# The last stage of a graph-attention and expert kernel: software-pipelined rows, routing in five rounds, results scattered from the slots

### What does this kernel compute?

```python
# x (6250, 256), 100000 edges sorted by dst; 3 x transformer_conv (8 heads of 32)
def transformer_conv(x, src, dst, edge_attr, p, heads, d):
    ...
    out = jax.ops.segment_sum(w[:, :, None] * vj, dst, num_segments=n)   # w: softmax over the edges of a node
    xr = x @ p['Wskip'] + p['bskip']
    beta = jax.nn.sigmoid(jnp.concatenate([out, xr, out - xr], axis=-1) @ p['Wbeta'])
    return beta * xr + (1.0 - beta) * out
x = x + gnn(layernorm(x))          # three transformer_convs in a row
# then 8 experts, one per token, capacity C = 977 rows each:
def ffn(h, gate_w, gate_b, w1, b1, w2, b2):        # h = layernorm(x)
    probs = softmax(h @ gate_w + gate_b)
    idx = argmax(probs); prb = probs[idx]
    one_hot = jax.nn.one_hot(idx, E)
    pos = (jnp.cumsum(one_hot, axis=0) * one_hot).sum(-1) - 1
    kept = pos < C
    buf = zeros((E, C, D)).at[idx, where(kept, pos, C)].set(h, mode='drop')
    hmid = relu(einsum('ecd,edf->ecf', buf, w1) + b1[:, None, :])      # F = 1024
    ybuf = einsum('ecf,efd->ecd', hmid, w2) + b2[:, None, :]
    return nan_to_num(ybuf[idx, minimum(pos, C - 1)] * (prb * kept)[:, None])
return x + ffn(...)
```

### Which lines change?

VectorE's work on a pair becomes `slot(p)`: the attention of pair p and the residual and norm of pair p-1 alternate, instruction by instruction, and the logits of pair p-2 are taken in the same slot. ScalarE and TensorE have unrolled loops to match. Each round of five pairs (ten blocks) is routed as soon as its logits are there, with a running count carried over, and its rows are scattered straight from SBUF. A slot now has 514 words: normalised row, residual row, token number, gate weight. The row loop also stores the residual to the output; while the experts run, VectorE finishes each tile of slots and GpSimd scatters it to the output rows by token number. Empty slots carry a number out of bounds and write nothing. The slots are filled with zeros, and then with that number, ahead of the first projection and behind it. The diff shows the new lines; most lines that go are left out.

```diff
+RW = 2 * D + 2
+AT_TOK, AT_WGT = 2 * D, 2 * D + 1
+NOWHERE = 1 << 20
...
+    slots_dram = dram("slots_dram", (EXPERTS * CAPP, RW))
...
             def slots(m, r):
...
+                if not isinstance(m, int):
+                    for i in range(4):
+                        sp.wait_ge(o_st[i], m * (4 * 16) + (r * 32 - 32))
+                sp.dma_start(xs[r], slots_dram[ds(m * (2 * CAPP) + r * CAPP, CAPP), :]
                              .rearrange("(t p) d -> p t d", p=P)).then_inc(xs_in[r], 16)
...
+            sp.wait_ge(s["h_ready"], H_LAST + PAIRS)
+            sp.wait_ge(x2_st[1], 2 * EU * 16)
+            sp.wait_ge(sc_done[1], 2 * CB * 16)
             for r in range(2):
                 weights(0, r)
...
+            sp.wait_ge(x2_st[0], 3 * EU * 16)
+            sp.wait_ge(sc_done[0], 3 * CB * 16)
             for r in range(2):
                 slots(0, r)
...
         def moe_pool(pool):
...
+            pool.wait_ge(s["nowhere_st"], 16)
+            for m in range(LOOPS):
+                pool.wait_ge(s["slots_ready"], m + 1)
+                for j in range(CB):
+                    pool.indirect_dma_start(slots_dram, bass.IndirectOffsetOnAxis(ap=slotw[:, m % 2, j:j + 1], axis=0),
+                                            rows2[:, m % 2, j, :], None, bounds_check=EXPERTS * CAPP - 1,
+                                            oob_is_err=False).then_inc(sc_done[m % 2], 16)
+            pool.wait_ge(x2_st[0], 3 * EU * 16)
+            pool.wait_ge(x2_st[1], 2 * EU * 16)
+            def give_out(m, r):
+                for t in range(CT):
+                    n = min(P, 2 * HALF - t * P)
+                    pool.wait_ge(s["fo_done"], m * (2 * CT) + (r * CT + t + 1))
                     held(pool)
...
+                    pool.indirect_dma_start(out, bass.IndirectOffsetOnAxis(ap=xsI[r][0:n, t, AT_TOK:AT_TOK + 1], axis=0),
+                                            fo[0:n, t % 4, :], None, bounds_check=NPAD - 1,
+                                            oob_is_err=False).then_inc(o_st[t % 4], 16)
             with pool.Fori(0, EXPERTS // 2) as m:
                 for r in range(2):
...
+                    give_out(m, r)
...
+            def finish(m, first):
                 for r in range(2):
                     dve.wait_ge(w_ex[r], m * (5 * 16) + 5 * 16)
...
+                    dve.wait_ge(xs_in[r], m * 16 + 16)
                     for t in range(CT):
                         n = min(P, 2 * HALF - t * P)
                         bank = (psA, psT)[t % 2]
+                        fc.at(m * (2 * CT) + (r * CT + t))
                         dve.wait_ge(s["y_mm"], m * (2 * CT) + (r * CT + t + 1 + 2 * CT))
...
+                        dve.tensor_tensor(ty[0:n, :], bank[0:n, 0:D], b2b[0:n, r, :], ALU.add).then_inc(s["y_ev"], 1)
+                        dve.wait_ge(s["y_ev"], m * (2 * CT) + (r * CT + t + 1 + 2))
+                        fc.link(dve.tensor_scalar(tz[0:n, :], ty[0:n, :], xs[r][0:n, t, AT_WGT:AT_WGT + 1], None,
+                                                  ALU.mult))
+                        fc.inc(dve.tensor_scalar(fin[0:n, :], tz[0:n, :], 0.0, 0.0, ALU.mult, ALU.is_equal))
+                        fc.inc(dve.tensor_scalar(cl[0:n, :], tz[0:n, :], HUGE, 10000.0, ALU.is_ge, ALU.mult))
+                        fc.link(dve.tensor_scalar(nn[0:n, :], tz[0:n, :], -HUGE, -10000.0, ALU.is_le, ALU.mult))
+                        fc.link(dve.tensor_tensor(cl[0:n, :], cl[0:n, :], nn[0:n, :], ALU.add))
+                        held(dve)
+                        fc.inc(dve.copy_predicated(cl[0:n, :], fin[0:n, :].bitcast(I32), tz[0:n, :]))
+                        if t >= 4 or r or not first:
+                            dve.wait_ge(o_st[t % 4], m * (4 * 16) + (r * 32 + t // 4 * 16))
+                        fc.wait()
+                        dve.tensor_tensor(fo[0:n, t % 4, :], cl[0:n, :], xs[r][0:n, t, D:2 * D], ALU.add
+                                          ).then_inc(s["fo_done"], 1)
+                        dve.wait_ge(s["fo_done"], m * (2 * CT) + (r * CT + t + 1))
+            rounds(dve, EXPERTS // 2, finish)
...
+            for p in range(PAIRS + EU):
+                r, q = p % EU, p - EU
+                sp.wait_ge(s["h_ready"], LAYERS * PAIRS + p + 1)
+                if p < PAIRS:
+                    sp.dma_start(xr[:, r, :, :], pair_rows(skip_rows, p)).then_inc(xr_in[r], 16)
+                    sp.dma_start(lx[:, r, :, :], pair_rows(a["x"], p)).then_inc(x_in[r], 16)
+                if q >= 0:
+                    sp.dma_start(pair_rows(out, q), rows2[:, q // EU % 2, 2 * r:2 * r + 2, D:2 * D]
+                                 ).then_inc(x2_st[q // EU % 2], 16)
...
+            pool.wait_ge(s["zt_ready"], 1)
+            FR_ = SLOT_ROWS // FILLS
+            for i in range(FILLS):
+                for at, n in ((0, D), (D, D + 2)):
+                    pool.dma_start(by_part[:, i * FR_:(i + 1) * FR_, at:at + n],
+                                   zt[:, 0:n].unsqueeze(1).to_broadcast([P, FR_, n])).then_inc(s["zero_st"], 16)
             turn(0)
+            pool.wait_ge(s["zero_st"], FILLS * 32)
+            pool.wait_ge(s["nowhere_set"], 1)
+            pool.dma_start(by_part[:, :, AT_TOK:AT_TOK + 1],
+                           nowhere[:, :].bitcast(F32).unsqueeze(1).to_broadcast([P, SLOT_ROWS, 1]),
+                           allow_slow_non_contiguous=True).then_inc(s["nowhere_st"], 16)
...
+            for p in range(PAIRS + 2):
+                q = p - 1
+                if 0 <= q < PAIRS:
+                    deviations(PAIRS + q)
+                    for n in range(2):
+                        gi = (LAYERS * PAIRS + q) * 2 + n
+                        act.wait_ge(s["tr_done"], gi + 1 + 2 * EU)
+                        act.wait_ge(s["mm_done"], gi + 1)
+                        act.activation(hT[:, n, :, :].rearrange("p c t -> p (c t)"), (psG, psT)[n][:, 0:D],
+                                       ACT.Copy).then_inc(s["hT_done"], 1)
+                if p < PAIRS:
+                    mixing((LAYERS - 1) * PAIRS + p)
+                if p % EU == 1 and p > EU:
+                    act.wait_ge(s["lm_ready"], p // EU)
+                    act.activation(flat3(ex), flat3(eq), ACT.Exp).then_inc(s["ex_ready"], 1)
...
+            def count(m):
+                pe.wait_ge(s["oh_ready"], m + 1)
+                pe.matmul(psA[:, 0:CB * EXPERTS], tri[:, :], flat3(oh), start=True, stop=True)
+                pe.matmul(psB[:, 0:CB * EXPERTS], ones[:, :], flat3(oh), start=True, stop=True
+                          ).then_inc(s["cnt_mm"], 1)
+            for p in range(PAIRS):
+                it = LAYERS * PAIRS + p
+                if p % EU == 1 and p > EU:
+                    count(p // EU - 1)
+                pe.wait_ge(s["h_ready"], it + 1 + EU)
+                for n in range(2):
+                    pe.wait_ge(s["hT_done"], it * 2 + n + 1)
+                    for c in range(2):
+                        last = pe.transpose((psG, psT)[n][:, c * P:(c + 1) * P],
+                                            rows2[:, p // EU % 2, p % EU * 2 + n, c * P:(c + 1) * P], ident[:, :])
+                    last.then_inc(s["tr_done"], 1)
+                for n in range(2):
+                    pe.wait_ge(s["hT_done"], it * 2 + n + 1 + 2)
+                    pe.wait_ge(s["ev_done"], it * 2 + n + 1)
+                    for c in range(2):
+                        last = pe.matmul(psQ[:, 2 * n, 0:EXPERTS], hT[:, n, c, :], gw[:, c, :],
+                                         start=(c == 0), stop=(c == 1))
+                    last.then_inc(s["mm_done"], 1)
+            count(LOOPS - 1)
...
+            ea = Chain(dve, s["last_sums"], 8)
+            eb = Chain(dve, s["last_mix"], 5)
+            rt = Chain(dve, s["route"])
+            ovs = (ov, q1)
+            bc = lambda x: x.unsqueeze(3).to_broadcast([P, 2, HEADS, HD])
+            over = lambda w: w[:, :].unsqueeze(1).to_broadcast([P, 2, D])
+            per_token = lambda v: v.unsqueeze(2).to_broadcast([P, CB, EXPERTS])
+            e8_bc = e8[:, :].unsqueeze(1).to_broadcast([P, CB, EXPERTS])
+            def route_1(m):
+                gates = lg[:, m * CB:(m + 1) * CB, :]
+                dve.wait_ge(s["ev_done"], G_ALL + (m + 1) * CB + 2)
+                rt.link(dve.tensor_reduce(mx, gates, AX, ALU.max))
+                rt.link(dve.tensor_tensor(eq, gates, per_token(mx), ALU.subtract))
+                dve.sem_inc(s["lm_ready"], 1)
+                rt.link(dve.tensor_scalar(oh, eq, 0.0, None, ALU.is_equal))
+                rt.link(dve.tensor_tensor(oh, oh, e8_bc, ALU.mult))
+                rt.link(dve.tensor_reduce(ms, oh, AX, ALU.max))
+                rt.link(dve.tensor_tensor(oh, e8_bc, per_token(ms), ALU.is_equal))
+                dve.sem_inc(s["oh_ready"], 1)
+            def route_2(m):
+                par = m % 2
+                before, after = carry[:, par, :], carry[:, 1 - par, :]
```

(225 more changed lines are left out.)

132 lines of the change are left out of this document (17 added, 115 removed).

### Where does the old version spend its time?

The page is one execution under the profiler, slowest core; times in us unless marked ns, Lnnn a source line. Parts: engine busy times, 40 slices in busy tenths (PEclk is TensorE's granted clock), DMA queues, the critical chain, the costliest instruction groups (busy, mean ns, idle before and its releaser), DMA issues.

```text
span 5433.0 us, 111542 instructions
## 1 busy us (share of the span) xinstructions
PE 4577.1 (84%) x21799; PEld 3445.1 (63%) x21800; DVE 4163.7 (77%) x9780; ACT 2529.9 (47%) x6983; POOL 2860.4 (53%) x3099
## 2 busy tenths in 40 slices
PE   5989999999979899999998889999999973149980
PEld 3457777777744677777777447777777752136750
DVE  4569999999978799999998878999999988500018
ACT  0146666666610566666665016666666643212210
POOL 2157777777601677777775127777777731220004
PEclk9989999999999899999999999999999985569995
DMA  4468888888733788888886448888888853322114
GB/s 154 148 218 249 249 251 248 252 252 248 232 119 135 242 246 252 253 245 255 251 248 191 141 146 248 255 252 250 253 250 253 252 169 104 117 65 95 63 58 133
DMA packets 579713, 1092.53 MB, mean 201 GB/s; under 512 B 116077, under 2 KB 377629, under 8 KB 579632
## 3 DMA queue, kind: packets, MB, share of 16 engines
q0 software_dynamic: 246976, 814.13, 47.7%
q1 hardware_dynamic: 325456, 271.02, 16.9%
q10 hardware_dynamic: 7200, 6.56, 0.3%
HBM read 969.02 MB, written 122.43 MB: 201 GB/s over the span
## 4 chain that ended last, share of the span: by engine, by line
PE 32%; DVE 32%; issue 22%; POOL 6%; DMA 5%; DVEq 3%; ACT 1%; SPq 0%; POOLq 0%; ACTq 0%
DVE s_W L1505 9%; PE psA L1140 8%; PE psQ L1084 7%; PE psQ L1056 5%; POOL s_ring L878 5%; PE psQ L609 4%; DMA s_ring<-kv_dram,s_idxb 3%; PE psA L623 2%; PE psT L623 2%; DVE s_prod L1425 2%; DVE s_prod L1431 1%; DVE psA L1518 1%; DVE s_M L1482 1%; PE psA L1127 1%; DVE s_F L1480 1%
## 5 line engine op out<-in xcount | busy, mean ns | idle before, releaser
L878 POOL DMA_INDIRECT s_ring<-kv_dram,s_idxb x2640 | 2552.7, 967 | 982.7 <-issue 752.2
L1140 PE MATMUL psA<-s_W,s_G 128*128 128x272 f32 x5280 | 1488.8, 407 | 101.0 <-DVE psA L1518 95.3
L1084 PE MATMUL psQ<-s_qring,s_OH 128*128 128x264 f32 x5280 | 1460.1, 402 | 47.8 <-DVE s_prod L1431 26.0
L1084 PEld LDWEIGHTS psQ<-s_qring,s_OH 128*128 128x128 f32 x5280 | 944.9, 193 | 200.8 <-issue 57.9
L1140 PEld LDWEIGHTS psA<-s_W,s_G 128*128 128x128 f32 x5280 | 903.4, 191 | 244.3 <-issue 140.1
L1425 DVE TENSOR_TENSOR s_prod<-psQ,s_ring 128x1024 f32<-128x1024 f32 x660 | 802.7, 1216 | 266.5 <-PE psQ L1084 127.9
L1505 DVE TENSOR_TENSOR s_W<-s_ring,s_PP 128x256 f32<-128x256 f32 x2640 | 945.1, 420 | 32.1 <-PE psA L1140 10.2
L925 ACT ACTIVATE s_G<-s_iota_r,s_ndl 128x128 f32<-128x128 f32 x2640 | 880.0, 391 | 10.8 <-PE psA L1064 10.7
L1440 DVE TENSOR_REDUCE s_alpha<-s_prod 128x32 f32<-128x1056 f32 x660 | 826.9, 1253 | 27.8 <-DVE s_prod L1431 0.7
L978 ACT ACTIVATE s_acc<-psA x1320 | 518.2, 393 | 568.7 <-PE psA L1127 544.7
L940 ACT ACTIVATE s_OH<-psG 128x512 f32<-128x512 f32 x660 | 394.1, 597 | 611.8 <-PE psG L1073 600.5
(11 more groups left out here) (234 smaller groups left out, 4422.1 us busy)
## 6 DMA issues: line engine op xcount, KB each, us to landing
s_qring<-qx_dram SPq DMA_DIRECT2D x1320, 132.0 KB
s_ring<-kv_dram,s_idxb POOLq DMA_INDIRECT x2640, 3.8
qx_dram<-s_ring POOLq DMA_DIRECT2D x75, 521.0 KB, 4.4
kv_dram<-s_ring POOLq DMA_DIRECT2D x75, 512.0 KB, 3.2
s_G<-qx_dram SPq DMA_DIRECT2D x75, 257.0 KB, 2.8
s_res<-res_dram SPq DMA_DIRECT2D x165, 64.5 KB
slots_dram<-s_prod POOLq DMA_DIRECT2D x16, 512.0 KB, 9.6
s_ring<-in_w SPq DMA_DIRECT2D x16, 512.0 KB, 4.7
```

The lines of the kernel that those rows point to most:

```text
L878: pool.indirect_dma_start(kv[:, an.r, t, :], None, kv_dram, bass.IndirectOffsetOnAxis(ap=idxb[:, an.r, t:t + 1], axis=0)).then_inc(kv_in[a ...
L1084: last = pe.matmul(psQ[:, j, 0:QW], OH[:, j, :], qring[:, 2 * x.i + h, :], start=True, stop=True)
L1140: last = pe.matmul(here, G[:, q.r, q.i * J + j, :], W[:, q.half, j, :, :].rearrange("p h w -> p (h w)"), start=False, stop=True, skip_grou ...
```

### What were the times without the change?

| | us |
|---|---|
| median of 3 runs | 5448.13 (5444.53 to 5448.14) |
| the profiled execution | 5436.4, its span 5433.0 |
| busy: TensorE / VectorE / ScalarE / GpSimd | 4577.1 / 4163.7 / 2529.9 / 2860.4 |
| mean granted TensorE clock | 0.937 of full speed |

### Faster or slower?

Faster: a run takes 3.1% less time than it did.

The kernel takes 5274.09 us after the change (median of 4 runs, 5269.88 to 5278.25) and 5446.33 us before it (5442.73 to 5448.14): a ratio of 0.9685, 95% interval 0.9668 to 0.9701. The profiled execution took 5273.96 us, its span 5272.2.

The account below looks back on a forecast made before the run. Where the change acts one engine works at a time, with VectorE bounding the row stretch. Terms -145 - 96 + 60 = -181 us, some 5 us back for the fill, gave 5272 us; predicted 5270, range 5215 to 5315.

Parts of the forecast that it names:

- The finish under the experts: After the last expert: finish runs beside TensorE's tiles, 3.3 under 3.45 us each, leaving some 10 us behind: -145 us.
- Rows straight from SBUF to the slots: Between rows and experts: four fifths of the scatters go under the rows, 37 instead of 133 us left: -96 us.
- The row pipeline: Row stretch: VectorE waits some 3.3 us for each exponential, slot 12.2 us for 10, one slot more to fill: +60 us.
- Filling the experts' slots: At the start: the wider fill of the slots costs some 5 us.

### Why was the prediction right in time and wrong in two of its terms?

**The main cause.** The kernel took 5274.09 us for 5446.33, and 5270 were predicted. After the last expert the kernel before gathered 50 blocks of results and combined them, 155 us in which TensorE did nothing. The changed kernel does this work on VectorE while TensorE computes the next tile of the same expert, and 13.7 us are left: -141.3 us between the traces. That the overlap, and not less work, is what pays was shown by taking it away: with TensorE waiting for each tile's finish the kernel took 5545.87 us instead of 5274.09, slower than the 5444.95 that the kernel before measured beside it (part of this loss is TensorE's clock, which fell in the gaps).

**The finish under the experts (predicted -145 us, measured -141.3).** The step held. A tile's finish is 3.28 us of VectorE (3.3 predicted) beside 3.45 us of TensorE, and TensorE never waits for it: it is busy all of the 390 us of a window among the experts, and their stretch is 447.9 us after 449.9. The tail is 13.7 us where 10 was said.

**Rows straight from SBUF to the slots (predicted -96 us, measured -100.7).** The step held: the last logits and routing, ten scatters and a wider slot load are left, 33.9 us where 37 was said. The parts can be read from the traces. A scatter is issued every 1.29 us and no longer every 2.14, since no index copy stands between: about 42 us over 50. GpSimd's lines before and after:

```profile
4720.12 0.98 POOL L522 DMA_INDIRECT slots_dram<-s_ring,s_idx  x1 [0.90 <-POOL s_idx L518]
```

```profile
4789.29 0.98 POOL L503 DMA_INDIRECT slots_dram<-s_ring,s_prod  x1 [0.30 <-issue]
```

Forty of the fifty scatters are issued under the row work: at 1.29 us another 52 us. The first of the other ten is issued 11.3 us after the last normalisation where the first of the fifty came after 22.3, as no rows are stored and read back in between: 11 us. The slot load of twice the width takes back 3.4 us. That the overlap counts was shown by a run: with VectorE held after each of the first four rounds until its scatters had landed, the kernel took 5339.87 us, 66 us more.

**The row pipeline (predicted +60 us, measured +20.2).** One half of the step was right: VectorE asks for an exponential that ScalarE takes only after transposes, copies and a table load of 1.28 us. The wait measured 3.06 us for 3.3, 53.3 us over the stretch, and with the exponential moved ahead of the copies it fell to 2.9 us and the whole to 5224.99 us. The half that failed is the rest of the slot (one step of the new row loop, `slot(p)`): the prediction kept the 8.8 us that VectorE had been busy with a pair and added the wait, "8.8 + 3.4 = 12.2 us". (Its total is loose, too: 25 slots of 2.2 us more are 55 us, with a whole slot more 67.) VectorE's work did not stay at 8.8 us. A slot without routing is 10.5 us, so all but the wait takes 7.5; with 3.06 us of waiting in it, it is still only 0.7 us longer than the 9.8 us that a pair took before. In the trace before two operations over 512 elements, of which the second waits for the first, begin 0.72 us apart; in the slot, where the two chains alternate and neighbours do not depend on each other, they begin 0.60 us apart. VectorE's timeline before and after:

```profile
4616.42 0.69 DVE L1339 TENSOR_TENSOR s_W<-s_qring,s_tew 128x512 f32<-128x512 f32 x1
4617.14 0.69 DVE L1340 TENSOR_TENSOR s_W<-s_W 128x512 f32<-128x512 f32 x1
```

```profile
4560.04 0.68 DVE L1609 TENSOR_TENSOR s_W<-s_qring,s_tew 128x512 f32<-128x512 f32 x1
4560.64 0.68 DVE L1613 TENSOR_TENSOR s_ring<-s_W,s_ring 128x512 f32<-128x512 f32 x1
```

In the second pair the next operation begins before the first has ended (4560.64 against 4560.72). The changed kernel has the comparison in itself, as its first slot holds one chain alone. There the same operations are 0.73 us apart again:

```profile
4512.17 0.69 DVE L1609 TENSOR_TENSOR s_W<-s_qring,s_tew 128x512 f32<-128x512 f32 x1
4512.90 0.69 DVE L1616 TENSOR_TENSOR s_W<-s_W 128x512 f32<-128x512 f32 x1
```

That first slot takes 4.3 us and the last one, which holds the other chain alone, 5.1 (from 4772.04, when its exponential is there, to 4777.13): 9.4 us one after the other, 7.5 in alternation. So alternating the chains took some 2 us out of a pair, and the order of ScalarE's work put 3.06 us back. The four routings inside the rows, which the prediction put at nothing, cost about 1 us each: a round's three slots with and behind the routing take 32.5 to 32.7 us for 31.6, as VectorE does this work in time in which it would have waited for the exponential.

**Filling the experts' slots (predicted +5 us, measured +51.8 in the set-up and up to 11 behind it).** The term was mis-sized by an order of magnitude. The prediction gave 5 us for a wider fill (16.8 MB for 8.4) with no row behind it, and did not ask who waits behind the fills. They now begin after the index gathers, when the set-up goes through a chain of small transfers that each must land before the next step; a read of 3.4 KB of metadata landed after 40.80 us, where it took 1.90 before, with the fills holding the DMA engines at 99% of their time. With the same fills issued between the stores of the first projection, the first store left at 81.1 instead of 142.0 us and the kernel took 5224.51 us: 49.6 us back. Whether the same bytes in the old place, ahead of the index gathers, would have cost less was not run. Of the 11 us behind the set-up 8 are one read of the gather indices, 10.05 us for 1.78, right behind the store of the out-of-bounds number into 8192 slots (32 KB, 20.0 us to landing). That this store delays it was not tested by itself; the read stays at 8.45 us with the fills moved, which fits.

The Trainium skill, "DMA: Bandwidth & Descriptors", section "Queues, rings and completion order", says that a DMA engine takes turns between the queues with work, a whole packet at a time. The trace agrees so far as the small read did land while fills were still in flight, but it took 21 times as long; no run here shows the turns themselves.

**The sum.** The terms were forecast to -176 us and came to -160.8 between the traces (-172 between the medians). That the time was met is luck: an error of +58 us at the start stood against one of -40 us in the rows. Had only one of the two been known, the forecast would have been farther off.

### What carries over to other kernels?

Work that stands alone at the end belongs under the engine that bounds the stage ahead of it, as long as its time per tile stays below that engine's (here 3.28 against 3.45 us); and a gap per tile costs more than its length where the clock falls in it (34.9 us an expert for 22.9 us of gaps). Initialise large buffers where a bound stage leaves the DMA engines idle, not beside a chain of small dependent transfers. Two independent chains that alternate take less of VectorE than one behind the other (7.5 for 9.4 us a pair). When two iterations are interleaved, look at each engine's program order: what the next slot asks for first must not stand behind what the present slot finishes last.

### What did the runs show of the hardware that was not expected?

- VectorE: neighbours that do not depend on each other begin 0.60 us apart, those where the second waits for the first 0.72 us, for the same 512 elements; alternating two chains took a pair from 9.8 us, 8.8 of them busy, to about 7.5 beside the wait. The Trainium skill, "VectorE: DVE Perf Modes", section "The DRAIN you can't avoid", says that chaining operations without semaphores does not skip the flush between them, but also that a next operation which is not held starts earlier. The trace agrees with the second: without a wait between them an operation begins 0.08 us before the one ahead has ended, and with one 0.03 us after it.
- ScalarE: a table load of 1.28 us is exposed only by its place. Behind the copies it stood in a wait of 3.06 us; with the exponential ahead of them, 0.3 us of wait was left at most. The Trainium skill, "ScalarE: Activation LUTs", section "What ACT_TABLE_LOAD costs", gives 1283 ns for the load and about 1380 ns more for a drain at each switch. The trace has the 1283 ns to the digit, but no such drain: the load begins 0.02 us after the copy ahead of it ends, and the exponential follows within 0.01 us. The measurement decides here.
- TensorE: with a gap of 3.2 to 3.6 us behind each tile of 16 products the granted clock was 0.86 over 100 us, where it had been 1.00 without gaps, and the mean product 473 and 536 ns for 379, so that an expert lost 13.7 us to the clock beside the 22.9 us of the gaps themselves.
- DMA: a 3.4 KB read took 40.80 us with fills on another queue holding the DMA engines 99% of their time, and 1.90 us in the kernel before, where they were done by then.
